# A transformer layer with routed experts: VectorE's low-part subtractions placed behind a wait for the scattered rows

**Profiler page.** The page is one execution under the profiler, slowest core; times in us unless marked ns, Lnnn a source line. Parts: engine busy times, 40 slices in busy tenths (PEclk is TensorE's granted clock), DMA queues, the critical chain, the costliest instruction groups (busy, mean ns, idle before and its releaser), DMA issues.

```text
span 344.6 us, 6015 instructions
## 1 busy us (share of the span) xinstructions
PE 249.5 (72%) x1474; PEld 188.9 (55%) x1474; DVE 240.6 (70%) x774; ACT 137.0 (40%) x279; POOL 168.4 (49%) x154
## 2 busy tenths in 40 slices
PE   0006585899989989899899897601999999999000
PEld 0005442566748547466475654500999999999000
DVE  0366639295997987969869425684688888888285
ACT  1002154757465665575567652100343344443000
POOL 3777545565558768484343505173145454545200
PEclk9999899899999999999999999855799999999855
DMA  6453238421213218320010105355145443442397
GB/s 208 71 120 124 30 73 239 132 31 18 30 16 77 47 16 264 90 61 33 0 62 0 63 0 192 116 168 140 49 114 147 139 140 104 144 125 75 116 353 268
DMA packets 30654, 36.13 MB, mean 105 GB/s; under 512 B 3999, under 2 KB 28321, under 8 KB 30369
## 3 DMA queue, kind: packets, MB, share of 16 engines
q1 hardware_dynamic: 17968, 18.94, 18.7%
q0 software_dynamic: 8016, 12.63, 15.4%
q10 hardware_dynamic: 4640, 4.21, 3.7%
HBM read 23.26 MB, written 13.42 MB: 106 GB/s over the span
## 4 chain that ended last, share of the span: by engine, by line
PE 37%; DVE 21%; POOL 14%; DMA 12%; issue 10%; ACT 4%; SPq 1%; DVEq 0%; POOLq 0%; ACTq 0%
PE ps L469 8%; PE ps L471 7%; PE ps L470 7%; POOL x_rows L445 6%; PE ps L534 6%; POOL h L358 5%; DMA raw<-y_rows 4%; PE ps L682 3%; DMA h<-w_word,widx 3%; DMA h<-w_seg,sidx 3%; PE ps L703 2%; DVE bn L955 2%; POOL qst L432 1%; DVE h L974 1%; ACT qst L747 1%
## 5 line engine op out<-in xcount | busy, mean ns | idle before, releaser
L534 PE MATMUL ps<-prob,vz 128*128 128x512 f32 x128 | 63.2, 614 | 6.0 <-ACT prob L769 5.8
L451 POOL DMA_INDIRECT y_rows<-yd,to_row x39 | 38.2, 980 | 47.8 <-DVE yd L1303 45.0
L445 POOL DMA_INDIRECT x_rows<-rows,dest x32 | 35.2, 1101 | 29.6 <-DVE dest L1137 21.1
L747 ACT ACTIVATE xT_hi<-ps 128x256 fp32r<-128x256 f32 (+1 forms) x47 | 19.8, 421 | 72.5 <-PE ps L682 43.1
L534 PEld LDWEIGHTS ps<-prob,vz 128*128 128x128 f32 x128 | 22.7, 193 | 25.0 <-ACT prob L769 12.5
L769 ACT ACTIVATE prob<-ps 128x512 f32<-128x512 f32 x64 | 34.7, 599 | 3.4 <-PE ps L521 3.4
L519 PE MATMUL ps<-qT,kpad 128*128 128x512 f32 x64 | 31.5, 546 | 4.8 <-ACT kpad L747 2.3
L358 POOL DMA_INDIRECT h<-w_word,widx x16 | 25.5, 1593 | 8.8 <-DMA h<-w_pos 5.3
L358 POOL DMA_INDIRECT h<-w_seg,sidx x16 | 25.2, 1575 | 5.2 <-issue 3.1
L469 PE MATMUL ps<-w_hi,xT_hi 128*128 x78 | 26.2, 335 | 0.7 <-ACT xT_hi L747 0.7
L682 PE MATMUL ps<-cf,vz 128*128 128x128 f32 x78 | 16.2, 294 | 13.3 <-DMA vz<-x_rows 13.2
(11 more groups left out here) (141 smaller groups left out, 702.6 us busy)
## 6 DMA issues: line engine op xcount, KB each, us to landing
vz<-x_rows SPq DMA_DIRECT2D x39, 129.0 KB, 2.2
raw<-w SPq DMA_DIRECT2D x4, 1024.0 KB, 7.5
raw<-y_rows SPq DMA_DIRECT2D x16, 256.0 KB, 5.4
prob<-b SPq DMA_DIRECT2D x2, 1024.0 KB, 7.2
out<-h ACTq DMA_DIRECT2D x8, 256.0 KB, 5.4
h<-w_pos SPq DMA_DIRECT2D x3, 512.0 KB, 3.6
x_rows<-pad_rows ACTq DMA_DIRECT2D x1, 903.0 KB, 5.4
y_rows<-yd,to_row POOLq DMA_INDIRECT x39, 3.1
```

What stands on the lines that cost most here:

```text
L445: nc.gpsimd.indirect_dma_start(out=x_rows, out_offset=bass.IndirectOffsetOnAxis(ap=dest[:, t, k:k + 1], axis=0), in_=rows[:, t % (2 * RBUF ...
L451: nc.gpsimd.indirect_dma_start(out=y_rows, out_offset=bass.IndirectOffsetOnAxis(ap=to_row[:, t:t + 1], axis=0), in_=slot_y[:, n, :], in_of ...
L534: ins = nc.tensor.matmul(bank(V_BANK), vz[:, p % 2, a, g * P:(g + 1) * P], prob[:, a, g, :], start=(g == 0), stop=(g == KVH - 1))
L747: nc.scalar.activation(out_ap, in_ap, ACT.Copy).then_inc(done, 1)
```

**Starting point.**

- time, median of 3 runs: 347.62 us (346.37 to 347.92)
- the profiled execution, its own time: 346.41 us
- its span in the profile: 344.6 us
- busy: PE, DVE, POOL, ACT: 249.5, 240.6, 168.4, 137.0 us
- mean granted clock of TensorE: 0.925
- DMA, over the span: 36.13 MB, mean 105 GB/s

**Computes.**

```python
h = tok_embedding_and_norm(x, mask, W_word, W_pos, W_seg, gamma, beta)   # [16, 128, 256]
h = h + attention(layernorm(h), Wq, Wkv, Wproj)
# experts, on xf = layernorm(h), flattened to [2048, 256]
scores = xf @ W_gate + b_gate
topk_val, topk_idx = top_k(scores, 2)
w = einsum("nk,nke->ne", topk_val, one_hot(topk_idx, 8))
u = relu(einsum("nd,edh->neh", xf, W1) + b1)
y = einsum("neh,ehd->ned", u, W2) + b2
return h + einsum("ned,ne->nd", y, w)
```

**Change tried.** DVE waits, ahead of the four subtractions that give `w2_lo`, until both semaphores that count the scattered rows have their full value. The subtractions themselves, and the order of DVE's instructions, stay as they are.

```diff
@@ -1252,6 +1252,8 @@
             dve.wait_ge(table_steps, TABLE_STEPS)
 
 
+            for n in range(RBUF):
+                dve.wait_ge(rows_sent[n], 16 * 2 * TOPK * (PAIRS // RBUF))
             for c in range(PIECES):
                 low_weights(w2_f, c, PIECES + c + 1)
 
```

**Predicted.** TensorE was taken to bound the expert stage, its start set by a chain of waits. The scatters' gain was to be used up by DVE's moved work, giving no change: 347.7 us, 8 in 10 between 346.3 and 349.2 us.

**After the run.** Slower: a run takes 0.54% more time than it did.

With 13 runs on each side the kernel takes 348.65 us (347.29 to 350.29) in place of 346.53 us (346.09 to 348.68). The ratio is 1.0054, with a 95% interval of 1.0031 to 1.0076: slower by 1.87 us (0.0054 x 346.53; the two medians by themselves are 2.12 us apart).

A forecast was written before the change was run, and what follows sets the result against it.

The forecast's parts named there:

- What bounds the stage: Expert stage, 245.1 to 260 us: TensorE busy 14.79 of 14.90 us, so a shifted start passes to the end almost unreduced.
- The contention: Last two scatters, 1.83 and 1.97 us, overlap DVE's four subtractions; without that 0.96 us each, 1.88 us less.
- The landing: Scattered rows before the expert stage: landing at 235.3 to 236.1 us instead of 237.12 us.
- The DMA share of 0.82: DMA engines 0.82 busy from 231 to 236 us, so transfers keep part of the scatters' 1.88 us gain.
- The register loads: DVE's register loads for the slots, idle-time work before, follow the moved subtractions: an estimated 0.3 us.
- The clock: Clock at 0.50 before the expert stage, 0.99 from 245.1 us; its rise shifts with the dense matmuls by similar tenths.
- The sum: DVE's first low part starts at 240.2 to 241.1 us instead of 240.66 us; scatter gain used up.
- the strongest way to slower: Transfers keep the landing at 237.1 us; low part starts at 242.1 us, 1.4 us late; 349.6 us with later clock.
- The likeliest case: Whole kernel: no change, 347.7 us; chance 0.73 of staying within 0.5%.

**Why the prediction came out as it did.**

The change put DVE's wait for the scattered rows ahead of its four subtractions, the low parts of the second expert weights. It made the kernel slower, by a ratio of 1.0054 (1.0031 to 1.0076), 1.87 us.

**Main cause.** Behind the landing there was room for about 3.2 us of DVE work: in the trace after, DVE starts its subtractions at 239.37 us, and the load of slot 0 (the experts' first 128 rows), its transposes and ACT's high part are done at 242.61 us. The change put 4.63 us there. So slot 0's low part started 1.30 us after ACT was ready (243.91 us), where before it had followed at once, and nothing was won in exchange, because the landing came no earlier. With half of the subtractions behind the wait the kernel took 0.9992 of the time before; with all of them done twice it took 1.0174, and the experts' first product moved by a further 4.78 us. With the subtractions ahead of the same wait it took 0.9996. A threshold between half and all, a full price beyond it, and a free wait: that is the work's place on the path.

**What bounds the stage: right.** The prediction said that TensorE is full in the expert stage and that a late start passes to the end. The experts' first product started 1.78 us late and the last one ended 1.97 us late, counted from the start of the eighth-last scatter.

**The contention: right.** It said that the subtractions slow GpSimd's scatters from 0.96 to 1.83 and 1.97 us and that the change ends this. After the change both took 0.96 us, with half of the subtractions moved only the overlapped one took 1.83 us. The Trainium skill, "SBUF — State Buffer", section "Who interferes with whom", says that a VectorE operation with two SBUF inputs contends with a GpSimd instruction that reads SBUF. The subtractions have two inputs in SBUF and the scatters read their rows' destinations there; these numbers agree.

**The landing: wrong, and the step that failed.** It read from the profile that the last scatter's descriptors, done when GpSimd's instruction ends, would be ready 1.88 us earlier and would let the rows land 1.0 to 1.8 us earlier. They landed 0.57 us later. The paddings, rows that SP and ACT write into the same table, were in flight as before in seven profiles, those of the kernels before and after and of five variants. In these the last row landed 13.41 to 14.03 us after the eighth-last scatter's start, whether the descriptors were done at 9.93 or at 11.82. With the paddings issued only after the landing and the descriptors done at 9.94, it landed at 11.52. So with early descriptors the paddings' transfers hold the landing back. The DMA share of 0.82 that the prediction cited was a sign of it; it was taken as a small tax.

In the kernel before, the scatter alone is enough to explain the landing, as its busy time by stretch shows:

```profile
234.00:235.00 1.00, 0.00 (x0) 0.00 (x0) 1.00 (x2) 0.00 (x0) 1.00 (x1) 0.50 0.77 233
235.00:236.00 1.00, 0.00 (x0) 0.00 (x0) 0.83 (x1) 0.00 (x0) 0.53 (x1) 0.50 0.05 4
236.00:237.00 1.00, 0.00 (x0) 0.00 (x0) 0.00 (x0) 0.00 (x0) 0.00 (x0) 0.50 0.37 132
```

The DMA engines were nearly idle from 235 to 236 us, then they moved one scatter's 132 KB, and the rows landed 1.59 us after their descriptors were done, as they did without paddings (1.58 us). So the prediction read the chain before the change rightly; what it missed is a second limit, the shared transfers, that lay at nearly the same time and took over when the first one moved. The 0.57 us is no larger than the spread of those landings, so how much of it belongs to the change is open. With the subtractions left out and the wait kept, and PE's address operations as they were, the kernel took 1.0023 of the time before (1.0000 to 1.0045); a later landing may be worth up to that.

That the landing trails the transfers shows in the busy time by stretch of the kernel after:

```profile
232.50:237.40 4.90, 0.00 (x0) 0.00 (x0) 0.07 (x1) 0.00 (x0) 2.00 (x3) 0.50 0.95 221
237.40:239.10 1.70, 0.00 (x0) 0.00 (x0) 0.00 (x0) 0.00 (x0) 0.00 (x0) 0.50 0.01 2
```

The DMA engines are busy at 0.95 on average until 237.4 us and then nearly idle, and the rows are signalled as landed at 239.15 us. The Trainium skill, "DMA: Bandwidth & Descriptors", section "Queues, rings and completion order", says that the increment of a semaphore lands only after all earlier writes of that DMA engine, across its queues. By that rule the rows' signal waits for the paddings' writes too, and the trace fits it; which part is this order and which is the sharing of the engines was not separated, so the cause of the last 1.7 us stays open.

**The register loads: wrong by 0.3 us.** It added 0.3 us for DVE's loads of slot registers behind the subtractions; no run shows this term. The loads ran beside the subtractions: the chain shows 1.00 us of them while three subtractions were still ahead, and slot 0's low part followed the last subtraction without a gap. Before the change they began beside the subtractions too (231.6 us, with the subtractions from 231.20 us).

**The clock: not settled.** It gave the later rise of TensorE's clock a few tenths. Between 245.1 and 260 us the granted clock was 0.85 on average in place of 0.99; the whole execution ran 1.46 us later and the first product another 1.78 us. From the first product to the end of the last one it took 77.65 us in place of 77.46, 0.19 us more. In the four other kernels that do the same work on PE in this stage, with the paddings where they were, that stretch took 77.38 to 78.00 us, so 0.19 us can't be told from the spread.

**The sum.** It put slot 0's low part between 0.4 us early and 0.5 us late (its own times, 240.2 and 241.1 against 240.66 us, give 0.5 early and 0.4 late); it was 1.79 us late. What happened is what it had named as the strongest way to slower, a landing that stays, for which it worked out 1.4 us and 349.6 us. The range (346.3 to 349.2 us) held the measured 348.65 us, but that is owed to its width and not to the expected course. The likeliest case, no change at 347.7 us, was not what happened, though the ratio lies only just over half a per cent, an outcome to which it had given 0.19.

**What to carry to other kernels.**

Moving work behind a wait is free only up to the time that the other engines need after that wait: here 3.2 us, into which 2.36 us of subtractions fitted and 4.63 us did not. Before crediting a faster issue of a transfer, ask what else is in the same DMA engines and when that would be done: here the descriptors were ready 1.88 us earlier and the rows landed no earlier, because the other transfers were a second limit close behind the first. When an experiment leaves work out, look at the sequencer's instruction counts too, since a changed operand can change the address arithmetic of the bounding engine.

**What was not expected of the hardware.**

- The time from a scatter's issue to its landing was 4.99 us beside 1.0 MB of paddings and 2.54 us without them; in the first case 1.7 us of it passed with the DMA engines at a share of 0.01.
- Two address operations of 32 ns fewer per slot on PE's sequencer went with 0.056 us less per slot (1.935 to 1.879 us) and, over 39 slots, about 2.2 us, although the matmul rows show PE busy 20.00 of 20 us between 260 and 280 us. In this comparison the tile that the second product reads also changed; with the tile and the operations put back a slot took 1.936 us.
